# A decoder layer with two attentions and an integer feed-forward: later splits of the queries, a rearranged start, bounds in three operations and unread products

**Profiler page.** The page is one execution under the profiler, slowest core; times in us unless marked ns, Lnnn a source line. Parts: engine busy times, 40 slices in busy tenths (PEclk is TensorE's granted clock), DMA queues, the critical chain, the costliest instruction groups (busy, mean ns, idle before and its releaser), DMA issues.

```text
span 349.2 us, 12360 instructions
## 1 busy us (share of the span) xinstructions
PE 268.3 (77%) x4897; PEld 170.9 (49%) x4899; DVE 309.9 (89%) x708; ACT 251.3 (72%) x504; POOL 191.7 (55%) x393
## 2 busy tenths in 40 slices
PE   3678989799999999999999877898884276301991
PEld 2445656466666666666666544555552132000561
DVE  5756799899999999999999976999989579997794
ACT  2134788698988888888888874778782299902995
POOL 6233879857665766676667725665331018302285
PEclk9999999999999999999999996999996557655696
DMA  1352233232332333323423222332000000000035
GB/s 53 86 165 70 76 110 96 80 111 85 109 110 80 109 110 87 101 80 113 115 78 102 69 79 73 109 94 57 21 3 0 1 2 0 0 0 0 0 92 151
DMA packets 48992, 25.13 MB, mean 72 GB/s; under 512 B 6440, under 2 KB 48808, under 8 KB 48936
## 3 DMA queue, kind: packets, MB, share of 16 engines
q1 hardware_dynamic: 46936, 23.76, 23.7%
q10 hardware_dynamic: 2000, 0.59, 0.7%
HBM read 9.39 MB, written 2.10 MB: 33 GB/s over the span
## 4 chain that ended last, share of the span: by engine, by line
POOL 37%; issue 24%; DVE 19%; PE 9%; ACT 4%; DMA 3%; SPq 2%; POOLq 1%; ACTq 0%; DVEq 0%; another core or an unknown queue 0%
POOL rstd L561 7%; DVE h_ext L1023 5%; DVE h_ext L1024 5%; POOL arena_h L589 3%; POOL var_eps L558 3%; POOL parts_cq L394 3%; DVE neg_max L909 3%; POOL parts_cq L392 3%; POOL parts_ck L394 3%; POOL x_bias L578 2%; POOL parts_ck L392 2%; POOL parts_sq L394 2%; POOL parts_sk L394 2%; POOL parts_sq L392 2%; SPq L427 2%
## 5 line engine op out<-in xcount | busy, mean ns | idle before, releaser
L909 DVE TENSOR_REDUCE neg_max<-ps 128x8 f32<-128x1024 f32 x128 | 156.5, 1223 | 15.2 <-PE ps L1146 14.7
L721 ACT ACTIVATE probs<-ps 128x1024 f32<-128x1024 f32 x64 | 65.6, 1025 | 23.2 <-PE ps L1153 23.2
L712 ACT ACTIVATE probs<-ps 128x1024 f32<-128x1024 f32 x64 | 65.7, 1026 | 19.8 <-PE ps L1153 16.4
L1146 PE MATMUL ps<-arena_h 31*128 31x128 f16 x1024 | 53.5, 223 | 22.7 <-DVE neg_max L909 10.9
L1146 PEld LDWEIGHTS ps<-arena_h 31*128 31x128 f16 x1024 | 31.2, 95 | 57.7 <-DVE neg_max L909 39.7
L1153 PE MATMUL ps<-arena_h 32*128 32x128 f16 x1024 | 52.4, 220 | 0.7 <-ACT probs L721 0.6
L558 POOL TENSOR_TENSOR var_eps<-mean_var,eps_col 128x1 f32<-128x1 f32 x64 | 12.2, 191 | 66.0 <-DVE mean_var L893 66.0
L1174 PE MATMUL ps<-probs,arena_q 128*32 128x128 f32 x1024 | 42.5, 285 | 0.9 <-ACT u_sb L731 0.9
L1174 PE MATMUL ps<-probs,arena_h 128*32 128x128 f32 x1024 | 41.7, 281 | 0.0
L561 POOL TENSOR_TENSOR rstd<-var_eps,minus_half 128x1 f32<-128x1 f32 x64 | 35.2, 551 | 5.1 <-POOL var_eps L558 0.2
L1153 PEld LDWEIGHTS ps<-arena_h 32*128 32x128 f16 x1024 | 29.9, 94 | 1.7 <-ACT probs L721 1.0
(11 more groups left out here) (164 smaller groups left out, 622.6 us busy)
## 6 DMA issues: line engine op xcount, KB each, us to landing
arena_h<-parts_sq SPq DMA_DIRECT2D x48, 64.0 KB, 1.9
arena_h<-parts_ck SPq DMA_DIRECT2D x48, 64.0 KB, 2.3
arena_h<-parts_cq SPq DMA_DIRECT2D x48, 64.0 KB, 2.2
arena_h<-parts_sk SPq DMA_DIRECT2D x45, 64.0 KB, 2.0
xT_in<-in_xT_dram SPq DMA_DIRECT2D x16, 128.0 KB, 2.4
xN_in<-in_xN_dram SPq DMA_DIRECT2D x16, 128.0 KB, 2.4
cT_in<-in_cT_dram SPq DMA_DIRECT2D x16, 128.0 KB, 2.5
cN_in<-in_cN_dram SPq DMA_DIRECT2D x16, 128.0 KB, 2.3
```

The costliest lines, as they stand in the source:

```text
L712: act.activation(probs[1][:, :], ps_s2, ACT.Exp, scale=SCALE).then_inc(ex, 1)
L721: act.activation(probs[0][:, :], ps_s2, ACT.Exp, scale=SCALE).then_inc(ex, 1)
L909: dve.tensor_reduce(neg_max[b.par][:, HH * half:HH * half + HH], ps_s1.rearrange("p (h k) -> p h k", h=HH), AXX, ALU.max, negate=True).the ...
L1146: ins = pe.matmul(ps_s1[:, at:at + S], q[r:r + MAX_AT, j, :], kk[r:r + MAX_AT, j, :], start=True, stop=True, skip_group_check=True)
```

**Starting point.**

| | before |
|---|---|
| time, median of three | 349.32 us (348.51 to 349.51) |
| time of the profiled execution | 350.94 us |
| its span | 349.2 us |
| VectorE busy | 309.9 us |
| ScalarE busy | 251.3 us |
| TensorE busy (products) | 268.3 us |
| GpSimd busy | 191.7 us |
| VectorE busy from 40 to 200 us | 157.0 of 160 us |
| VectorE busy from 15 to 40 us | 15.6 of 25 us |
| VectorE busy from 200 to 240 us | 34.4 of 40 us |
| granted TensorE clock, share of full | 1.00 to 260, 0.50 from 265 to 285, 0.64 to 0.84 from 285 to 300, 0.50 from 300 to 325, 1.00 from 330 to 340 |

**Computes.**

```python
def _affine_quantize(x):
    amin, amax = (jnp.min(x), jnp.max(x))
    scale = jnp.maximum((amax - amin) / 255.0, 1e-08)
    zp = jnp.clip(jnp.round(-amin / scale) + QMIN, QMIN, QMAX)
    q = jnp.clip(jnp.round(x / scale) + zp, QMIN, QMAX)
    return (q, scale, zp)
...
def _qlinear(x, W, b):
    xq, sx, zx = _affine_quantize(x)
    wq, sw = _sym_quantize(W)
    acc = jnp.einsum('bsh,oh->bso', xq - zx, wq)
    return acc * (sx * sw) + b
...
x = _layernorm(x + _L0_attn_ref(x, ...), axis=-1)
x = _layernorm(x + _L0_xattn_ref(ctx_1024, x, ctx_1024, ...), axis=-1)
x = _layernorm(x + _L0_ffn_ref(x, ...), axis=-1)
```

**Patch.** The split of cross queries is not made before the slot behind the one in which the keys of two pairs earlier are copied. At the start GpSimd clears the values' tile only behind the first split of keys, and clears the later self stacks, which VectorE cleared before; the four loads of cross weights go out from ScalarE's queue; the biases are turned behind the first projection of queries; the blocks and the setup products stand earlier; some cross stacks are cleared and the context is loaded at other slots. In the last slot of attention the new x stands behind the sum. In the feed-forward part the bounds take three operations instead of five, the third piece of x becomes integers on GpSimd, pieces of x are turned one unit later, 18 products that nothing reads are added on TensorE around the sharing of the extremes of h, and the last root is made in two halves, with its sum on VectorE.

```diff
-RNG, TOP, SC, INV, ZR, ZU, ZP, LO, HI, OUT, ROUT, EOUT = range(12)
+RNG, TOP, SC, INV, ZR, ZU, LO, HI, OUT, ROUT, EOUT = range(11)
...
-INVERSE_AT, X_SCALES, H_SCALES = 5, 12, 17
-DVE_PIECES = 3
+INVERSE_AT, X_SCALES, H_SCALES = 5, 11, 16
+DVE_PIECES = 2
...
-XT_AT, XN_AT, CT_AT, CN_AT = 8, 3, 8, 6
+XT_AT, XN_AT, CT_AT, CN_AT = 8, 3, 9, 6
...
-CROSS_RING_AT = (1, 3, 5, 7)
+CROSS_RING_AT = (1, 3, 5, 11)
...
+SUM_AHEAD = TASKS + 2
...
-    return [i for i in range(PAIRS) if max(C_POS[2 * i] - CQ_AT, S_POS[2 * i] + X1_TURNED) == k]
+    free = [C_POS[2 * (i - 2)] - FILL_AT + 1 if i > 1 else FIRST_SLOT for i in range(PAIRS)]
+    return [i for i in range(PAIRS) if max(C_POS[2 * i] - CQ_AT, S_POS[2 * i] + X1_TURNED, free[i]) == k]
...
-        qs = [sb(f"quant{i}", [128, 12]) for i in range(2)]
+        qs = [sb(f"quant{i}", [128, 11]) for i in range(2)]
...
+        rest_cleared = sem("later_self_stacks_cleared")
...
-        f_out, f_zr, f_ru = sem("out_scale_done"), sem("zero_point_done"), sem("out_root_unit_done")
+        f_le, f_out, f_zr, f_ru = sem("last_out_var_eps_done"), sem("out_scale_done"), sem("zero_point_done"), sem("out_root_unit_done")
...
-                sp.dma_start(wo_raw[:, :], woT_x).then_inc(w_cross, 16)
-                for j, w in enumerate((Wk, Wq, Wv)):
-                    sp.dma_start(small_w[:, j, :], w.unsqueeze(0).broadcast_to([H, E, E])).then_inc(w_cross, 16)
...
-                        sp.wait_ge(cleared, 1 if self_fill == 0 else 2)
+                        if self_fill < 2:
+                            sp.wait_ge(cleared, self_fill + 1)
+                        else:
+                            sp.wait_ge(rest_cleared, 1)
...
+            pool.wait_ge(split_done["sk"], 1)
...
-                if k == -1:
+                if k == -2:
+                    pool.memset(arena_h[:, (RING + 2) * words:2 * RING * words], MROW_PAIR)
+                    pool.memset(arena_h[:, 2 * words:RING * words], 0.0).then_inc(rest_cleared, 1)
...
-                pool.tensor_scalar(c(ZU), c(ZR), -MAGIC, -128.0, ALU.add, ALU.add).then_inc(q_step, 1)
+                pool.tensor_scalar(c(ZU), c(ZR), -1.0, MAGIC, ALU.mult, ALU.add).then_inc(q_step, 1)
...
-                pool.tensor_scalar(c(ZP), c(ZU), -128.0, 127.0, ALU.max, ALU.min).then_inc(q_step, 1)
+                pool.tensor_scalar(c(LO), c(ZU), 0.0, -255.0, ALU.min, ALU.max).then_inc(q_step, 1)
...
-                pool.tensor_scalar(c(LO), c(ZP), -1.0, -128.0, ALU.mult, ALU.add)
-                pool.tensor_scalar(c(HI), c(ZP), -1.0, 127.0, ALU.mult, ALU.add).then_inc(f_lh, 1)
+                pool.tensor_scalar(c(HI), c(LO), 1.0, 255.0, ALU.mult, ALU.add).then_inc(f_lh, 1)
...
+                if g == NG - 1:
+                    pool.wait_ge(f_za, g - 3)
+                    pool.wait_ge(f_le, 1)
+                    for b in (0, 2):
+                        pool.tensor_tensor(r[:, 1, b:b + 2], r[:, 0, b:b + 2], minus_half[:, 0:1].broadcast_to([128, 2]),
+                                           ALU.pow).then_inc(f_rx, 1)
+                    break
...
+            act.dma_start(wo_raw[:, :], woT_x).then_inc(w_cross, 16)
+            for j, w in enumerate((Wk, Wq, Wv)):
+                act.dma_start(small_w[:, j, :], w.unsqueeze(0).broadcast_to([H, E, E])).then_inc(w_cross, 16)
...
-                if i >= 2:
+                if i - 2 >= DVE_PIECES:
+                    act.wait_ge(f_xp, i - 1 - DVE_PIECES)
+                elif i >= 2:
...
-                if hc == 1 and c == 0:
-                    x_to_words(3)
-                if hc == 0 and 1 <= c < NCH - 2:
+                if hc == 2 and c + 1 < NCH:
+                    xqT_out(c + 2)
+                if hc == 2 and c + 2 < NCH:
...
-                if hc == 1 and c + 1 < NCH:
-                    xqT_out(c + 2)
...
-                dve.memset(arena_h[:, RING * words + words:2 * RING * words], MROW_PAIR)
-                dve.memset(arena_h[:, words:RING * words], 0.0).then_inc(cleared, 1)
+                dve.memset(stack_words["sk"][1], MROW_PAIR)
+                dve.memset(stack_words["sq"][1], 0.0).then_inc(cleared, 1)
...
-                if k > LATE_STATS:
+                if LATE_STATS < k != SUM_AHEAD:
...
+                if k == SUM_AHEAD:
+                    for t in outputs(k):
+                        new_x(t)
...
+                step[0] += 1
+                dve.tensor_scalar(c(ZR), e[:, 1:2], c(INV), MAGIC, ALU.mult, ALU.add).then_inc(dve_step, 1)
...
-                own(dve.tensor_scalar(c(ZR), e[:, 1:2], c(INV), MAGIC, ALU.mult, ALU.add))
-                own(dve.tensor_scalar(c(ZU), c(ZR), -MAGIC, -128.0, ALU.add, ALU.add))
-                own(dve.tensor_scalar(c(ZP), c(ZU), -128.0, 127.0, ALU.max, ALU.min))
-                own(dve.tensor_scalar(c(LO), c(ZP), -1.0, -128.0, ALU.mult, ALU.add))
-                own(dve.tensor_scalar(c(HI), c(ZP), -1.0, 127.0, ALU.mult, ALU.add))
+                step[0] += 1
+                dve.tensor_scalar(c(ZU), c(ZR), -1.0, MAGIC, ALU.mult, ALU.add).then_inc(dve_step, 1)
...
+                own(dve.tensor_scalar(c(LO), c(ZU), 0.0, -255.0, ALU.min, ALU.max))
+                own(dve.tensor_scalar(c(HI), c(LO), 255.0, None, ALU.add))
...
-            x_ints(0)
-            x_ints(1)
+            for i in range(DVE_PIECES):
+                x_ints(i)
...
-            x_ints(2)
...
-            dve.wait_ge(f_rx, NG)
+            dve.wait_ge(f_ag, 4 * NG)
+            dve.tensor_scalar(o_root[g % 4][:, 0, :], o_mv[g % 4][:, :, 1], qs[1][:, EOUT:EOUT + 1], None,
+                              ALU.add).then_inc(f_le, 1)
...
+                if b % 2 == 0:
+                    dve.wait_ge(f_rx, NG + b // 2)
...
-            pe.wait_ge(columns, 1)
-            pe.wait_ge(w_b, 32)
-            for j in range(2):
-                last = pe.matmul(ps_t[:, j:j + 1], bqk_row[0:1, j, :], one_cell[0:1, 0:1], start=True, stop=True,
-                                 skip_group_check=True)
-            last.then_inc(b_turned, 1)
+            def turn_bqk():
+                pe.wait_ge(columns, 1)
+                pe.wait_ge(w_b, 32)
+                for j in range(2):
+                    last = pe.matmul(ps_t[:, j:j + 1], bqk_row[0:1, j, :], one_cell[0:1, 0:1], start=True, stop=True,
+                                     skip_group_check=True)
+                last.then_inc(b_turned, 1)
...
-                            pe.wait_ge(wg_ready, 2)
+                            pe.wait_ge(wg_ready, 1)
...
+                        if kk == 0:
+                            turn_bqk()
+                            pe.wait_ge(wg_ready, 2)
...
+                if k == 0:
+                    setup_products()
...
-                if k == 0:
-                    setup_products()
...
-                if hc == 1 and c < NCH - 1:
+                if hc == 2 and c < NCH - 1:
...
+            def unread_products(count):
+                for _ in range(count):
+                    pe.matmul(bank(0), w1_q[:, 0:128], w2_q[:, :], start=True, stop=True)
...
+            pe.wait_ge(f_xo, NP)
+            pe.wait_ge(f_mx, 2 * (NU + 1) - 6)
+            unread_products(10)
...
+            unread_products(8)
...
-            pe.wait_ge(f_g, NU + 1)
```

**Forecast.** VectorE was taken to set the pace through attention (157.0 us busy of 160), so only stages where it waits could give time. Gains of 4.5 + 3.5 + 2.0 + 1.2 = 11.2 us gave 338.1 us, range 334.0 to 343.0.

**After the run.** New time over old: 0.972, so faster.

The changed kernel takes 338.81 us (338.16 to 341.93, four runs); the kernel before takes 349.19 us with the runs made beside it. The ratio is 0.972, with a 95% interval of 0.966 to 0.979: 10.4 us less.

The account below looks back on a forecast made before the run.

Parts of the forecast that it names:

- Late slots: End of attention, 206 to 218 us: splitting cross queries one slot later recovers 4.5 of VectorE's 5.5 us of gaps.
- Start: First slots of attention: earlier weights' copies, keys' copy and blocks, less GpSimd's added clearing, give 3.5 us in all.
- the weights' copies: Start: copies taking 2.05 us beside GpSimd's clearing of a large tile gain 1.0 us with it behind the first splits.
- the keys' copy of the second pair: Start: pair 1's keys' copy leaves SyncE four issues earlier, worth 1.3 us.
- a wait behind the setup products: Start: VectorE's 2.52 us wait for the fourth pair of score products; blocks a slot earlier give some 1.7 us.
- more clearing on GpSimd: Start: GpSimd's clearing takes back part of the gains, leaving 3.5 us in all.
- Feed-forward before the extremes: Before VectorE's gapless run of extremes from 286.30 us: idle time, conversion, scale steps and last new_x give 2.0 us.
- scale steps: Feed-forward part before the extremes: some 0.4 us of four scale steps saved.
- Behind the extremes: End of feed-forward: raised clock, bounds in three operations and a halved last root, capped by ScalarE's normalisations, give 1.2 us.
- the cap: Behind the extremes: ScalarE's normalisations end 1.1 us before VectorE's last, limiting this part to 1.2 us.
- unread products raise TensorE's clock before the residual products: Behind the extremes: four residual products take 3.78 us at the lower clock; unread products should raise it before them.
- The last root in two halves: Behind the extremes: halving the last root takes 0.6 us off VectorE's last 1.79 us of waiting.

**Why the prediction was right in sum, and which terms were mis-sized.**

The main cause of the 10.4 us is that VectorE's waits in three places were taken away, while its work stayed nearly the same (309.9 and 307.5 us busy). Run alone in the kernel before, the later split of the queries takes off 3.0 us (346.08 against 349.07) and the rearranged start 3.1 us (346.13 against 349.24). The 4.3 us that are left are a remainder and not a measurement: the two single gains are known to 2.2 to 3.7 and to 1.0 to 3.6 us, and the moved slots of the context's load and of a clearing are in it too. Most of it should belong to the feed-forward part and the last slot of attention, which weren't run alone; in the two traces these stages take 4.98 us less, and over all the traces with the whole old or the whole new part 3.6 to 5.1. The forecast was 338.1 us, and 338.81 was measured.

The terms were sized on one execution of the kernel before, of 350.94 us, 1.75 above its median of 349.19. Three of its stages were the longest of their kind, as the traces of kernels with the same part show: the start (42.62 us, against 41.30 in the other one), the late slots (40.91, against 39.72 and 39.37) and the part behind the extremes of h (31.24, against 30.41 and 30.19). TensorE was longer at its lower clock in all three.

**Late slots, forecast 4.5 us.** The step that was mis-sized is the 4.5 of 5.5 us of waits. The argument was that GpSimd stood 5.98 and 3.93 us for a copy of keys before it split queries, with the root of the next norm behind the split in its queue, so that VectorE starved. That mechanism is shown: with the split one slot later and nothing else changed, GpSimd's two waits fall to 1.11 and 1.89 us and the stage takes 36.01 us, not 40.91. Taken out of the changed kernel it costs 3.4 us. The stage itself gave 4.3 us in the changed kernel; by time it was worth 3.0 to 3.4. The term was too large by 1.1 to 1.5 us. The stage took 39.37 to 40.91 us in three kernels with the split at its old slot and 35.97 to 36.87 in five with it one slot later, so 2.5 to 4.9 us, and the forecast stood near the upper end since it was read from the dearest of the three. Nor did the root hold all of it: 2.25 of VectorE's 5.5 us of gaps ended with the root, the other 3.3 with products of TensorE. TensorE had itself been left idle, 2.30 us at one place, and its granted clock was 0.51 from 210 to 215 us; it fell in the two other kernels with the old slot as well (0.66 from 210 to 215, 0.71 from 215 to 220), and was 1.00 from 205 to 220 in all five with the later one. The forecast had no term for the clock.

**Start, forecast 3.5 us** (1.0 for the weights' copies, 1.3 for the keys' copy of the second pair, 1.7 for a wait behind the setup products, less some 0.5 for more clearing on GpSimd). Maximum 12 stands 3.79 us sooner, and the part alone is worth 3.1 us. The sum came near, but not by its steps. The weights' copies did shrink, from 2.05 to 0.23 us, once GpSimd cleared its tile later, and the first projection starts 1.76 us sooner; but the forecast gave the first maximum 1.0 us, and it gained 0.55, because the biases' products (1.01 us) were moved in between the two projections. The Trainium skill, page "SBUF — State Buffer", section "SBUF: two separate sides", says that GpSimd and VectorE share one pair of ports as an exclusive lock, and that where VectorE's operation needs both of its port pairs, as a float32 copy within SBUF can, the one that comes second is blocked for the whole instruction of the other. The trace agrees: the copies that began 0.6 and 0.75 us behind the start of a clearing of 2.66 us ended 0.1 us behind its end, and without it they took 0.23 us.

The keys' copy gave nothing: it was issued 2.24 us sooner, but VectorE waited 1.32 us ahead of that pair's first maximum before and after, since TensorE's projections, 1.22 and 1.06 us, stand ahead of the score products in both, and the lead stayed at 0.54 us. Nor did the added clearing take anything back up to there.

The last step was the wait of 2.52 us behind the setup products. It fell by 2.02 us, where 1.7 was forecast, and the cause forecast (GpSimd's blocks) is the smaller part: with the blocks early but the products at their old place the wait is 1.76 us, so 1.26 of the 2.02 come from TensorE's order. The products are now made in a pause in which TensorE waited for VectorE anyway, 1.01 us of it.

That makes a lead of 2.55 us at maximum 6. The way from there to 3.79 was not forecast at all, and it is chiefly a matter of TensorE's level, read from durations, since the profile gives the granted clock as 1.00 there: the same two projections take 1.22 us at 31.4 us in the kernel before, and 0.70 us in the changed one. In the kernel with only the later split, whose start is that of before, they took 0.70 us as well, and maximum 12 came 1.32 us sooner than in before. Measured against that one, the lead is 2.47 us. So by this comparison some 1.3 of the 3.79 us are one execution's late rise of the clock, and not the change's.

**Feed-forward before the extremes, forecast 2.0 us.** Right in sum, with two steps off by 0.3 to 0.4 us to either side. The steps were: an idle time of 1.03 us and one conversion of 0.53 leave VectorE's path, some 0.4 us of scale steps are saved, and 0.25 by the order in the last slot. Measured are 1.80 us between the reductions of x's and of h's extremes, and 0.23 us from maximum 116 to the former. Of the 1.80, 0.67 lie in the scale steps up to the first conversion (0.4 forecast) and 1.13 behind the first unit's extreme (1.56 forecast), where a wait of 0.34 us has come ahead of the second unit's. With the old feed-forward part the stage took 45.44 to 45.48 us in three kernels, with the new one 43.63 to 43.64 in five, so the part as a whole is shown; its steps were not run one by one.

**Behind the extremes, forecast 1.2 us.** This is the term that was most wrong in proportion: 2.95 us between the two traces. The stage took 31.24, 30.19 and 30.41 us in three kernels with the old feed-forward part, and 28.29 to 28.59 in four that have all of the new one: 1.6 to 2.95 us. The step that failed is the cap. It said that ScalarE's norms end 1.1 us before VectorE's last, which limits the whole part. They were laid out at their old pace of 12.24 us for 28, in which ScalarE waited for GpSimd's roots; as soon as the sums and with them the roots came sooner they ran in one piece of 10.03 us, and the cap moved. All eight traces go the same way. The norms begin 14.8 to 15.2 us behind the last extreme of h in each of them, and the sooner GpSimd begins its first root, the shorter they take:

```
first root, us behind the last extreme of h   12.40  11.90  11.67  11.23  10.86 to 11.15
ScalarE's 28 norms, us                        12.24  11.45  11.19  10.58  10.02 to 10.04
```

The first three are the kernels with the old feed-forward part, the fourth is the new one without unread products, the last column the four with all of it. The other step, that unread products raise TensorE's clock before the residual products, held in part: these took 1.98 to 2.10 us in three kernels and 3.00 in a fourth, and without the unread products 3.55. It was worth 0.7 to 1.0 us of the stage (29.31 us without, one trace), and nothing that the time shows (ratio 0.971 without them, 0.972 with them). The last root in two halves cut the last wait from 1.79 to 0.99 us, by 0.8, where 0.6 was forecast.

**What was not forecast.** From maximum 12 to 96, where VectorE never starves for long, the changed kernel took 1.34 us more (151.56 against 150.22). With the load of the context and the last clearing of a cross stack at their old slots, the time was 338.43 us, no measurable difference, and over that stage eight kernels spread from 149.39 to 152.63 us. Two of the longer ones have a dip of the clock in it: 0.50 from 68 to 70 us with the later split alone (152.63), and from 65 to 67 with the new start alone (151.53); the changed kernel has none. Whether any part of the change costs this 1.3 us, or it only differs from one execution to the next, stays open.

The errors lie on both sides. By time, the terms of 4.5, 3.5 and 3.2 us (the two of the end of attention and the feed-forward part together) came to 3.0, 3.1 and, as the remainder, 4.3: -1.5 and -0.4 against +1.1, so the sum of 11.2 stood closer to its 10.4 than the terms did to theirs. That closeness is in part luck.

**What to carry to other kernels.**

A queue serves in order, so look at what stands behind a long wait: here a split that nobody needed for several slots held a root that VectorE needed at once, and moving the split one slot later was worth 3 us with no work saved. Small products that are needed once belong into a pause of TensorE, not ahead of products that the bounding engine waits for. And an engine that seems to cap a stage must be priced at its pace without gaps (10.03 us here), not at the pace it had while it was being starved (12.24 us). Last, look at more than one profiled execution before a wait is priced: the same start reached maximum 12 at 42.62 and at 41.30 us.

**What the runs showed of the hardware.**

The time from the start of steady work on TensorE to the rise of its clock was not constant. Counted from the start of the residual products, or of the eight unread products ahead of them, it was about 6.0 us in the kernel before (323.52 to 329.6: 0.50 up to 329, 0.72 from 329 to 330, 1.00 behind), 3.8 and 4.3 in the two others with the old feed-forward part, 3.2 without unread products, and 3.3, 3.6, 3.7 and 5.5 in the four with them. The ten products ahead of the sharing of the extremes had raised it as they ended in the changed kernel, and it was back at 0.50 by 311 us, 4 us behind them; in two others it stayed at 0.50 throughout. The Trainium skill, page "TensorE: Matmul & The Clock Gate", Part 1, says that the same kernel can show different numbers of slow products from one run to the next; the traces agree. This variation is as large as what the unread products were worth.

In attention a stall of another engine reached the clock too: behind an idle time of TensorE of 2.30 us the granted clock was 0.51 for 5 us, in a stretch where it was 1.00 when the stall was taken away.

A clearing by GpSimd (128 x 3072 float32, 2.66 us) drew out whatever copy of VectorE lay beside it: two copies from 0.23 to over 2 us in the kernel before, a cast from 0.16 to 1.80 us in the changed one.
